# Graph attention layer on one core: keys projected ahead of the values in the first stage, other banks, two value sets behind the first scores

**Profiler page.** How to read it: one execution, slowest core, us unless ns; L and a number is a source line. 1 busy time by engine, 2 the same in 40 slices (tenths; PEclk the granted TensorE clock), 3 DMA queues, 4 the chain that set the end, 5 groups by cost and what they waited for, 6 DMA issues and landing times. The chain is left out here.

```text
span 697.3 us, 20306 instructions
## 1 busy us (share of the span) xinstructions
PE 658.4 (94%) x8326; PEld 472.3 (68%) x8326; DVE 570.9 (82%) x944; ACT 477.6 (68%) x916; POOL 540.9 (78%) x506
## 2 busy tenths in 40 slices
PE   4998999999999999999999999999999899899998
PEld 4565666666776677677766766777777567557767
DVE  5985899989999889999898698989867888575661
ACT  4774666666778748677786586778856788867550
POOL 3687789889999957899999678999967777461430
PEclk9998999999999999999999999999999999999999
DMA  8835501123001011120010112012000000000001
GB/s 289 270 74 151 172 31 40 55 66 103 2 2 33 2 62 62 55 85 2 3 32 32 54 40 78 17 46 78 2 2 3 1 2 3 1 1 31 24 17 53
DMA packets 20796, 36.21 MB, mean 52 GB/s; under 512 B 2752, under 2 KB 13280, under 8 KB 20704
## 3 DMA queue, kind: packets, MB, share of 16 engines
q1 hardware_dynamic: 20704, 34.92, 16.1%
HBM read 26.49 MB, written 2.10 MB: 41 GB/s over the span
## 5 line engine op out<-in xcount | busy, mean ns | idle before, releaser
L1374 POOL TENSOR_TENSOR prob_lo<-prob 128x512 f16<-128x512 f32 x382 | 436.6, 1167 | 70.2 <-ACT prob L868 69.5
L868 ACT ACTIVATE prob<-score 128x512 f32<-128x512 f32 x512 | 304.2, 597 | 146.3 <-PE score L458 138.9
L458 PE MATMUL early<-kT,qT 96*128 96x512 f16 x512 | 193.0, 382 | 13.8 <-DVE half_max L1168 13.4
L458 PE MATMUL score<-nidentb,mask_nat 128*128 128x128 bf16 x2048 | 199.4, 220 | 4.1 <-ACT qT L885 1.9
L458 PEld LDWEIGHTS ctx<-v_sb,prob 128*128 128x128 bf16 x2048 | 158.9, 98 | 59.6 <-ACT raw L890 11.1
L458 PE MATMUL score<-qT,kT 97*128 97x512 f16 x512 | 196.4, 384 | 0.0
L1168 DVE CUSTOM_DVE_ANT_0 early<-early,mask_nat,half_max 128x1024 f32<-128x1024 f32 x128 | 163.4, 1286 | 38.3 <-PE early L458 33.0
L458 PE MATMUL ctx<-v_sb,prob 128*128 128x65 f16 x2048 | 191.4, 193 | 1.3 <-ACT raw L890 0.9
L458 PE MATMUL ctx<-v_sb,prob_lo 128*128 128x65 f16 x2048 | 190.4, 193 | 0.0
L1168 DVE CUSTOM_DVE_ANT_0 early<-early,mask_nat 128x1024 f32<-128x1024 f32 x128 | 157.1, 1229 | 26.2 <-PE early L458 24.3
L458 PEld LDWEIGHTS ctx<-v_sb,prob_lo 128*128 128x128 f16 x2048 | 142.6, 97 | 49.6 <-issue 4.0
(11 more groups left out here) (165 smaller groups left out, 628.7 us busy)
## 6 DMA issues: line engine op xcount, KB each, us to landing
adj_in<-in_adj SPq DMA_DIRECT2D x26, 512.0 KB, 3.8
qT<-q_stage SPq DMA_DIRECT2D x48, 64.0 KB, 2.0
kT<-mask_nat SPq DMA_DIRECT2D x48, 64.0 KB, 2.0
raw<-in_x SPq DMA_DIRECT2D x4, 512.0 KB, 5.3
tgt<-in_L_gnn_h_target SPq DMA_DIRECT2D x4, 512.0 KB, 11.9
prob<-in_adj SPq DMA_DIRECT2D x4, 512.0 KB, 10.4
nT<-in_L_gnn_W SPq DMA_DIRECT2D x2, 1024.0 KB, 7.2
mask_nat<-in_x SPq DMA_DIRECT2D x1, 2048.0 KB, 8.7
```

Source lines behind the costliest of these rows:

```text
L458: return nc.tensor.matmul(dst, w, m, start=start, stop=stop, **more)
L868: nc.scalar.activation(prob[:, n % SLOTS, :], score[n % 2][:, :], ACT.Exp).then_inc(exp_done, 1)
L1374: nc.gpsimd.tensor_tensor(prob_lo[:, n % SLOTS, :], prob[:, n % SLOTS, :], prob_hi(n % SLOTS), ALU.subtract).then_inc(lo_sem["pool"], 1)
```

**Old kernel.**

| | before |
|---|---|
| median of 3 runs | 699.66 us |
| profiled execution, its own time | 699.08 us |
| span of the profile | 697.3 us |
| PE (TensorE) busy | 658.4 us, 94% |
| DVE (VectorE) busy | 570.9 us, 82% |
| POOL (GpSimd) busy | 540.9 us, 78% |
| ACT (ScalarE) busy | 477.6 us, 68% |
| start of the first score | 63.55 us |

**Reference program.**

```python
hs = layer_norm(relu(layernorm(x)), ln1_scale, ln1_bias)
ht = layer_norm(h_target, ln1_scale, ln1_bias)
q = (ht @ Wq + bq).reshape(T, H, HD) / sqrt(HD)
k = (hs @ Wk + bk).reshape(S, H, HD)
v = (hs @ Wv + bv).reshape(S, H, HD)
logits = where(edge_mask != 0, einsum('thd,shd->hts', q, k), NEG)
probs = softmax(logits, axis=-1)
ctx = einsum('hts,shd->thd', probs, v).reshape(T, D)
ht = layer_norm(ht + ctx @ Wo + bo, ln2_scale, ln2_bias)
out = x + ht + gelu(ht @ W1) @ W2
```

**Change tried.** The first stage on TensorE has a new order: keys 1 to 3 are projected before values 1; values 1 to 5 stand between the early products; values 6 stand behind `shift_row(0)` and early product 9, ahead of the first score; values 7 stand behind the second score. The banks of the projections and values and the waits that guard them change with it. ScalarE and VectorE follow the new order. VectorE makes six of the first eight half masks, GpSimd two. The context of the block before is turned at steps 2 and 5 of unit 2, where it was at 3 and 7.

```diff
-CT_AT = {(2, 3): 0, (2, 7): 1}
+CT_AT = {(2, 2): 0, (2, 5): 1}
+FIRST_DVE = 6
 def masks_dve(k, i):
-    return min(i + 1, TT) if k == 0 else PAIRS * k - TT + i + 1
+    return min(i + 1, FIRST_DVE) if k == 0 else PAIRS * (k - 1) + FIRST_DVE + i + 1
 def proj_bank(g, m):
-            return early[0][:, m * TB:(m + 1) * TB] if g == 1 else (ctx, aux)[m][:, :]
+            return early[g // TT][:, m * TB:(m + 1) * TB] if g in (1, TT) else (ctx, aux)[m][:, :]
 def value_bank(i):
-            if i < 2:
-                return early[1][:, i * TB:(i + 1) * TB]
-            return ((ctx, aux) if i in (4, 5) else score)[i % 2][:, :]
+            if i == 0:
+                return early[1][:, 0:TB]
+            return (score[0], score[1], ctx, aux, score[0], ctx, ctx)[i - 1][:, :]
# TensorE
                 project(0)
                 project(1)
                 turn_rows(2)
+                turn_rows(3)
                 values(0)
-                turn_rows(3)
                 project(2)
-                values(1)
                 turn_rows(4)
                 project(3)
-                values(2)
-                for i in range(2):
-                    early_scores(0, i)
                 project(4)
-                for e in range(1, RAMP + 2):
+                for e in range(RAMP + 1):
                     for i in range(2):
                         early_scores(e, i)
-                    if e + 2 < NT // 2:
-                        values(e + 2)
+                    if e < 4:
+                        values(e + 1)
+                    elif e == 5:
+                        values(e)
                 shift_row(0)
+                for i in range(2):
+                    early_scores(RAMP + 1, i)
+                values(6)
                 for n in range(AHEAD):
                     scores(n)
                     if n in (1, 3):
                         for i in range(2):
                             early_scores(RAMP + 2 + n // 2, i)
+                    if n == 1:
+                        values(7)
# ScalarE
                 features(3)
                 high_parts(2)
-                high_values(1)
                 features(4)
                 high_parts(3)
                 for k in range(1, 3):
                     target_deviation(k)
                 nc.scalar.activation(warm_c, eps_c, ACT.Exp).then_inc(act_link, 1)
+                high_parts(4)
+                high_values(1)
                 high_values(2)
                 feature_sum(0)
-                high_parts(4)
+                high_values(3)
+                high_values(4)
                 feature_sum(1)
-                for i in range(3, NT // 2):
-                    high_values(i)
+                high_values(5)
                 negated(0)
                 row_out(0)
+                high_values(6)
                 for n in range(AHEAD):
                     exponential(n)
+                    if n == 1:
+                        high_values(7)
# VectorE
                 low_parts(2)
                 target_stats(2)
-                low_values(1)
                 for i in range(2):
                     make_mask(0, i)
                 low_parts(3)
                 for i in range(2, TT):
                     make_mask(0, i)
+                low_parts(4)
                 maxima(0)
+                low_values(1)
+                maxima(1)
                 low_values(2)
-                maxima(1)
-                low_parts(4)
-                for e in range(2, RAMP + 1):
+                make_mask(0, 4)
+                maxima(2)
+                make_mask(0, 5)
+                for e in range(3, RAMP + 1):
                     maxima(e)
# GpSimd
-                for i in range(TT, PAIRS):
+                for i in range(FIRST_DVE, PAIRS):
                     make_mask(i)
```

More of the change, by code:

```diff
@@ L332, in mask_ready @@
         def mask_ready(eng, k, h):
+            eng.wait_ge(mask_dve, masks_dve(k, h * TT + TT - 1))
             if k == 0 and h == 1:
-                eng.wait_ge(mask_pool, TT)
-            else:
-                eng.wait_ge(mask_dve, masks_dve(k, h * TT + TT - 1))
+                eng.wait_ge(mask_pool, PAIRS - FIRST_DVE)
         def masks_free(eng, k):
@@ L485, in project @@
                     for m in range(DC):
-                        if g > 1:
+                        if g in (2, 3):
                             pe.wait_ge(kq_lo, DC * (0 if g == 2 else g - 1) + m + 1)
+                        elif g == TT and m == 0:
+                            value_read(pe, 0)
                         for c in range(DC):
@@ L500, in values @@
                         pe.wait_ge(wv_in, 16)
[L501 to L506, removed]
+                    elif i in (1, 2):
+                        pe.wait_ge(nT_done, DC * (len(GROUPS) - 1) + i)
+                    elif i in (3, 4):
+                        pe.wait_ge(kq_lo, DC * (len(GROUPS) - 2) + i - 2)
+                    elif i > 4:
+                        value_read(pe, (1, 3, 6)[i - 5])
                     for two in range(2):
@@ L523, in early_scores @@
                         if e == 1:
-                            value_read(pe, 1)
+                            pe.wait_ge(kq_lo, DC * len(GROUPS))
                         if h % 2 == 0 and t == 0:
@@ L547, in scores @@
                     if n < 2:
-                        value_read(pe, n + 6)
+                        value_read(pe, (5, 2)[n])
                     else:
@@ L590, in shift_row @@
                     if u == 0:
-                        value_read(pe, 5)
+                        value_read(pe, 4)
                     aux_free(("shift", u))
@@ L600, in mean_values @@
                     pe.wait_ge(feat_done, DC)
-                    value_read(pe, 4)
+                    value_read(pe, 7)
                     for c in range(DC):
@@ L864, in exponential @@
                     elif n == 0:
-                        act.wait_ge(mask_dve, TT)
-                        act.wait_ge(mask_pool, TT)
+                        act.wait_ge(mask_dve, FIRST_DVE)
+                        act.wait_ge(mask_pool, PAIRS - FIRST_DVE)
                     nc.scalar.activation(prob[:, n % SLOTS, :], score[n % 2][:, :], ACT.Exp).then_inc(exp_done, 1)
```

**Estimate beforehand.** Behind the first stage TensorE was taken to set the time, busy for 658.4 of 697.3 us. From 699.66 us, 1.0 for the front and 2.4 for the turned context were subtracted: 696.3 us, range 693.6 to 699.2.

**Effect.** The edit hardly moved the run time (-0.43%).

The changed kernel takes 696.33 us, the median of 7 executions (694.65 to 698.04), against 699.39 us before (7 executions): ratio 0.9957, 95% interval 0.9946 to 0.9969, so 0.31 to 0.54% faster. The profiled execution took 697.64 us, its span is 695.9 us.

What follows compares the result with a forecast made beforehand.

Steps and rivals of the forecast that it cites:

- The last maximum of unit 0 comes 2.5 us earlier: First stage: VectorE's 3.78 us wait for GpSimd's masks goes, two masks added to VectorE cost 1.28 us; 2.5 us gained.
- Values 6 and 7 add 3.1 us where TensorE sets the time: First scores: values 6 and 7 take 1.89 us each, about 0.7 us hides in the copy wait; some 3.1 us added.
- By these two terms the front is 0.6 us slower, and half of the 3.3 us lost to the clock comes back: 1.0 us faster: First stage: 2.5 us gained against 3.1 us added, then 1.6 us regained from the clock; about 1 us faster.
- The term of the clock: First stage, about 62.7 to 69.4 us: half clock cost about 3.3 us; half of this, 1.6 us, counted as regained.
- Three waits of 1.0 us for the copy, of which 2.4 us are gained: Turned context: TensorE's three waits for ScalarE's copy of aux, 3.1 us in all, go with the earlier turn; 2.4 us counted.
- a clock that falls just ahead of values 6: First stage: values 6 and 7 at half speed, 3.3 us more counted; about 702.5 us; slower was given 0.08.

**Why the prediction was right in its sum and wrong in three of its steps.**

The kernel got 3.06 us faster (699.39 to 696.33), where 699.66 to 696.3 had been forecast. Two causes made it, each shown by a kernel with that part alone. The main cause in the median is the new first stage: with it alone the kernel took 697.48 us, 1.9 to 2.0 us less than before. All units from the third on start 1.9 us earlier and keep this to the end. It does this through the clock, which no longer falls there, and not through less work. The second cause is the turn of the context of the block before: moved from steps 3 and 7 of unit 2 to steps 2 and 5, it no longer makes the shift row wait 1.0 us for ScalarE's copy. At full clock it is worth 2.6 us (694.7 us, against 697.2 to 697.7 with this part put back), but with it the clock was down in five of seven executions, in block 1 in the one that was traced. So what it gives in the median is 1.15 us, both alone (699.48 to 698.33) and on top of the new first stage (697.48 to 696.33). By the intervals, 1.0 to 2.3 us for the first part alone and 0.6 to 1.9 us for the second, it isn't certain which of the two is larger on average.

Step by step:

- **"The last maximum of unit 0 comes 2.5 us earlier."** It came 1.7 us earlier (its last record begins at 60.02 us, was 61.69). The wait of 3.78 us for GpSimd's mask went as forecast, and the two masks added to VectorE took 0.68 and 0.69 us, near the 0.64 counted. Mis-sized was what lies ahead of it: the low parts of the last keys now stand before the first maximum, which began at 47.23 us and not at 44.78, and two masks beside them took 2.79 us where they had taken 1.28.
- **"Values 6 and 7 add 3.1 us where TensorE sets the time."** By its terms 1.2 us of this are values 6 (1.89 less 0.7), and for these the rows agree: the first score began 1.97 us behind the start of the shift row's copy, where it had begun 0.64 behind it, 1.3 us more. Values 7 have no run of their own. But this is no price that another place would save: values 6 put back ahead of the shift row gave 0.1 to 0.3 us at full clock, since there they delay the last early product and with it the last maximum. That TensorE had a gap there doesn't mean that the gap was free.
- **"By these two terms the front is 0.6 us slower, and half of the 3.3 us lost to the clock comes back: 1.0 us faster."** Measured 1.9 us faster. The term of the clock was mis-sized: not half, but all of the half-clock stretch of the first stage, 6.8 us long, was gone in the profiled execution, and in six of eight executions of the kernel with the new first stage alone the clock was 0.999 or 1.0 throughout. What the stretch costs can be estimated: in the kernel with the turned context alone it happened to be half as long, and units 2 to 10 came 1.11 us earlier, twice that is 2.2 us; the same length in block 1 cost 3.0 us. By these two the new first stage is 0.3 to 1.1 us slower at equal clock, as the 0.6 us forecast, and its whole gain is the clock. The new split of the masks has a large part in it: with four masks on GpSimd again the kernel took 695.1 us at full clock, but 699.38 in the median, as the clock fell in nine of twelve executions; its trace has the full stretch in the first stage, and there unit 2 started 1.5 us later than before the change. Why the clock stays up with the new order was not shown beyond that.
- **"Three waits of 1.0 us for the copy, of which 2.4 us are gained."** The sum was near, 2.5 us, but it comes from two of them, 1.31 us in block 2 and 1.21 in block 3. In block 1 the wait went and came back: TensorE reached the next wait, for a maximum behind a VectorE operation of 4.46 us, that much earlier, and stood 2.78 us in one piece instead of 1.05 and 1.39 us.
- **Not foreseen at all: the clock in block 1.** TensorE worked at half clock for 6.8 us there in the profiled execution, which costs 3.0 us; in the middle group (696.3 us) the mean clock and the time say about half. With VectorE's four statistics moved one unit ahead, and nothing else, the wait shrank to 0.4 us at most, the clock stayed up in all four executions, and the kernel took 692.66 us. With the turn of the context put back the waits were apart again, and the clock stayed up in six of eight. And with the old first stage and the new turn the clock fell in block 1 too. So the fall there comes with the long wait, and not with the new first stage; but the wait makes it likely and not certain (two of seven executions of the changed kernel kept their full clock).

In the sum, 1.9 + 2.5 us gained and about 1.4 us lost in the median execution make 3.0. The forecast had 1.0 + 2.4: the underrated first stage and the overlooked block 1 cancelled. That the number came out so near is luck, and a right number here isn't a right account. The side on which it was said that it could end, a clock that falls just ahead of values 6, was not the one that happened; the fall came 180 us later.

The Trainium skill says on TensorE's clock (TensorE: Matmul & The Clock Gate, Part 1) that the gate passes either half of the pulses or all, by how busy the engine was lately, and that the number of slow matmuls differs between runs of one kernel. This case agrees: every stretch was granted 0.5 or 1.0, and one kernel took 694.65 to 698.04 us by how long it lasted.

**What to carry to other kernels.**

A wait that goes on the engine that sets the time is only gained if the engine doesn't reach the next wait earlier; look at what stands right behind it, and whether the two merge. Where TensorE is the bottleneck, judge a gap by its length in one piece as well as by its sum: 1.05 and 1.39 us with 2.0 us of work between cost 2.4 us in all, 2.78 us in one piece cost up to 3 us more through the clock. If the times of one kernel lie in groups, read the mean granted clock of each execution and compare the groups at the same clock before any cause is named.

**What the runs showed of the hardware.**

- VectorE's low part (two inputs in SBUF, 0.68 us at the shortest, 0.95 to 0.97 in the median) took 4.45 to 4.46 us at the same place in six kernels (that of before among them), while GpSimd ran low parts of 1.0 us each without a gap. With this one given to GpSimd, VectorE's next mask took 5.89 us, where the median of such masks is 0.82. The maxima, with one input in PSUM, took 1.20 to 1.29 us throughout. Before the change the held-up low part ended at 244.55 us, just after GpSimd's row (244.00); after the change it ended at 242.66, within the row, and the GpSimd operation of that moment took 1.37 us.
- The Trainium skill (SBUF — State Buffer, Who interferes with whom) has it that VectorE and GpSimd share a pair of ports, taken for a whole instruction by "whoever issues first", by VectorE only with two SBUF inputs or in a two-port mode. The kinds of operations that were held up agree. The length doesn't: by that rule the wait would end with the GpSimd instruction under way, at 1.04 us at most, and 3.8 us of wait went over about four of them. The measurement decides. Why only in unit 10 stays open: before the change GpSimd ran without a gap from 161.6 to 244.0 us, and the 20 other low parts of VectorE in that time took 0.68 to 1.50 us; with the statistics one unit earlier it ran without a gap to 245.3 us, and the low parts at that place took 1.34 and 1.41 us.
- The stretches at half clock had two lengths in the traces, 6.8 us and half of that. In block 1 the long one cost 3.0 to 3.2 us and the short one 1.4 to 1.7 (from the copy of unit 10 to that of unit 12, against 39.84 us without a fall). Five traces have a wait of 2.8 to 3.1 us in unit 10, and the clock fell in or just behind it in four; in the fifth, with values 6 ahead of the shift row, it stayed up there. Why the same kernel does one or the other was not settled.
